# A graph network kernel: segment sums by fp32 one-hot products in place of three bf16 parts, and a ring of 32 blocks

### Which function is being tuned?

```python
def gat_conv(x, src, dst, W, a_src, a_dst, bias):   # 4 layers, src/dst with self loops
    h = (x @ W).reshape(n, H, C)
    e = leaky_relu(alpha_src[src] + alpha_dst[dst], 0.2)
    ex = jnp.exp(e - emax[dst])
    denom = jax.ops.segment_sum(ex, dst, num_segments=n)
    alpha = ex / denom[dst]
    msg = h[src] * alpha[:, :, None]
    return jax.ops.segment_sum(msg, dst, num_segments=n).reshape(n, H * C) + bias
...
# later layers: segment sums of gathered rows, divided by the degree
agg = jax.ops.segment_sum(h[edge_type, col], row, num_segments=n)   # layer 2 (by relation)
agg = jax.ops.segment_sum(x[nbr], tgt, num_segments=n)              # layer 3
agg = jax.ops.segment_sum(h[src], dst, num_segments=n)              # layer 4
```

### Which lines change?

The rows stay fp32. The one-hots are fp32, each chunk's rows are multiplied once as fp32 by the fp32 one-hot, and the weights (and the ones that count edges) are fp32 too, with 4 columns instead of 12 for the weights. ScalarE has no part in a sweep any more, VectorE makes one-hots and weighs, and the splitting of the weights and the sum over their parts go away. The attention ring is 32 blocks instead of 28. The rest of the diff renames buffers that shared space with the parts.

```diff
--- before.py
+++ after.py
@@ -47,10 +47,10 @@
 ACC = G * D
 
 
-COLUMNS = ((D, 0), (3 * HEADS, ACC), (1, ACC), (3 * HEADS, 0))
+COLUMNS = ((D, 0), (HEADS, ACC), (1, ACC), (3 * HEADS, 0))
 TO_ACC, TO_WEIGHTS, TO_COUNT, TO_SCORES = range(4)
 BESIDE = 26
-HELD = 28
+HELD = 32
 WIDE = D + 2 * HEADS
 TRIO = 3
 
...
@@ -902,50 +902,20 @@
 
 def sweep_vector(k, dve, rows, label, blocks, weigh):
     nc, slots = k.nc, len(rows)
-    steps = 2 if weigh else 1
-
-    def last_part(n):
-
-        dve.wait_ge(k.rounded.sem, k.rounded.at(2 * n + 2))
-        nc.vector.tensor_tensor(k.parts[n % 2][:, 2, :], rows[n % slots][:, :], k.parts[n % 2][:, 1, :],
-                                ALU.subtract).then_inc(k.marks_ready.sem, 1)
-
     for n in range(blocks):
         i = slice(n * B, (n + 1) * B)
         if n >= 2:
             dve.wait_ge(k.swept.sem, k.swept.at(n - 1))
         nc.vector.tensor_tensor(k.member[n % 2][:, :, :], col(label[:, i], L), row(k.count16[:, 1:L + 1], B),
-                                ALU.is_equal)
+                                ALU.is_equal).then_inc(k.marks_ready.sem, 1)
         if weigh:
             dve.wait_ge(*rows_landed(k, slots, n))
             x = rows[n % slots].rearrange("p (a c) -> p a c", c=C)
             nc.vector.tensor_tensor(x, x, col(flat(k.expo[:, i, :]), C), ALU.mult).then_inc(k.weighed.sem, 1)
-        if n:
-            last_part(n - 1)
-
-        dve.wait_ge(k.rounded.sem, k.rounded.at(2 * n + 1))
-        x = rows[n % slots][:, :]
-        nc.vector.tensor_tensor(x, x, k.parts[n % 2][:, 0, :], ALU.subtract).then_inc(k.weighed.sem, 1)
-    last_part(blocks - 1)
-
-
-def sweep_scalar(k, act, rows, blocks, weigh):
+
+
+def sweep_tensor(k, pe, rows, group, blocks, weigh, count):
     nc, slots = k.nc, len(rows)
-    steps = 2 if weigh else 1
-    for n in range(blocks):
-        if n >= 2:
-            act.wait_ge(k.swept.sem, k.swept.at(n - 1))
-        if weigh:
-            act.wait_ge(k.weighed.sem, k.weighed.at(steps * n + 1))
-        else:
-            act.wait_ge(*rows_landed(k, slots, n))
-        nc.scalar.copy(k.parts[n % 2][:, 0, :], rows[n % slots][:, :]).then_inc(k.rounded.sem, 1)
-        act.wait_ge(k.weighed.sem, k.weighed.at(steps * n + steps))
-        nc.scalar.copy(k.parts[n % 2][:, 1, :], rows[n % slots][:, :]).then_inc(k.rounded.sem, 1)
-
-
-def sweep_tensor(k, pe, rows, group, blocks, weigh, count):
-    nc = k.nc
     for n in range(7):
         nc.tensor.matmul(k.ps[:, 512 * n:512 * (n + 1)], k.zeros[:, 0:P], k.zeros[:, :], start=True, stop=False,
                          skip_group_check=True)
@@ -956,21 +926,22 @@
         if weigh or count:
             p = 32 * (TO_WEIGHTS if weigh else TO_COUNT)
             pe.reg_load(k.sum_regs, group[p:p + 1, i:i + B])
-            to_sum = [pe.snap(r, min_val=ACC, max_val=ACC + (G - 1) * 3 * HEADS) for r in k.sum_regs]
+            to_sum = [pe.snap(r, min_val=ACC, max_val=ACC + (G - 1) * HEADS) for r in k.sum_regs]
         pe.wait_ge(k.marks_ready.sem, k.marks_ready.at(n + 1))
+        if weigh:
+            pe.wait_ge(k.weighed.sem, k.weighed.at(n + 1))
+        else:
+            pe.wait_ge(*rows_landed(k, slots, n))
         for b in range(B):
             one = k.member[n % 2][:, b, :]
-            for part in range(3):
-                last = nc.tensor.matmul(k.ps[0:L, bass.ds(to_acc[b], D)], one,
-                                        k.parts[n % 2][:, part, b * D:(b + 1) * D], start=False, stop=False,
-                                        skip_group_check=True)
+            last = nc.tensor.matmul(k.ps[0:L, bass.ds(to_acc[b], D)], one, rows[n % slots][:, b * D:(b + 1) * D],
+                                    start=False, stop=False, skip_group_check=True)
             if weigh:
-                last = nc.tensor.matmul(k.ps[0:L, bass.ds(to_sum[b], 3 * HEADS)], one,
-                                        k.share[:, (i + b) * 3 * HEADS:(i + b + 1) * 3 * HEADS], start=False,
-                                        stop=False, skip_group_check=True)
+                last = nc.tensor.matmul(k.ps[0:L, bass.ds(to_sum[b], HEADS)], one, k.expo[:, i + b, :],
+                                        start=False, stop=False, skip_group_check=True)
             if count:
-                last = nc.tensor.matmul(k.ps[0:L, bass.ds(to_sum[b], 1)], one, k.one16[:, 0:1], start=False,
-                                        stop=False, skip_group_check=True)
+                last = nc.tensor.matmul(k.ps[0:L, bass.ds(to_sum[b], 1)], one, k.one32[:, 0:1],
+                                        start=False, stop=False, skip_group_check=True)
         last.then_inc(k.swept.sem, 1)
 
 
@@ -979,8 +950,8 @@
     slots = len(rows)
     k.swept.base += blocks
     k.marks_ready.base += blocks
-    k.rounded.base += 2 * blocks
-    k.weighed.base += (2 if weigh else 1) * blocks
+    if weigh:
+        k.weighed.base += blocks
     for h in range(slots):
         k.gathered[h].base += 16 * B * len(range(h, blocks, slots))
 
...
@@ -1020,15 +987,6 @@
 
 
 TRIOS = -(-G // TRIO)
-
-
-def total(k, do):
-
-    nc = k.nc
-    do(nc.vector.tensor_reduce(k.r100[:, :].rearrange("p (g e) -> p g e", e=HEADS),
-                               k.ps[0:L, ACC:ACC + G * 3 * HEADS].rearrange("p (g n e) -> p g e n", n=3, e=HEADS),
-                               AX.X, ALU.add))
-    do(nc.vector.reciprocal(k.r100[:, :], k.r100[:, :]))
 
 
 def attention_layer(k, i):
@@ -1087,7 +1045,6 @@
             for n in range(2):
                 last = nc.scalar.activation(k.s_tmp[n], k.s_tmp[n], ACT.Exp)
             last.then_inc(k.act_done.sem, 1)
-            sweep_scalar(k, act, k.held, blocks, True)
 
         @block.vector
         def _(dve):
@@ -1105,7 +1062,7 @@
                 nc.vector.tensor_copy(flat(k.h[:, trio(q), :]), result(q, size(q))).then_inc(k.taken.sem, 1)
 
             if i:
-                total(k, lambda ins: ch(dve, ins))
+                ch(dve, nc.vector.reciprocal(k.r100[:, :], k.ps[0:L, ACC:ACC + G * HEADS]))
                 for q in range(3):
                     norm(q)
             for q in range(TRIOS):
@@ -1330,10 +1287,6 @@
     ch(dve, nc.vector.tensor_copy(k.expo[:, :, :].rearrange("p (r j) e -> p e j r", j=4), back[:, :, :, 0:ROWS]))
     dve.sem_inc(k.dve_done.sem, 1)
 
-    ch(dve, nc.vector.tensor_copy(k.spare, k.expo))
-    in_parts = k.share[:, :].rearrange("p (c n e) -> p c n e", n=3, e=HEADS)
-    thirds(k, k.spare, [in_parts[:, :, n, :] for n in range(3)], lambda ins: ch(dve, ins))
-
 
 def scores_in_parts(k, do):
 
...
@@ -1584,8 +1537,7 @@
 
         k.y = sb("y", [L, G, D])
         k.r25, k.r100, k.degree = sb("r25", [L, G]), sb("r100", [L, G * HEADS]), sb("degree", [L, G])
-        k.member = [sb(f"member{u}", [P, B, L], BF16) for u in range(2)]
-        k.parts = [sb(f"parts{u}", [P, 3, B * D], BF16) for u in range(2)]
+        k.member = [sb(f"member{u}", [P, B, L]) for u in range(2)]
 
         with ExitStack() as attending:
             k.h = sb("h", [L, G, D + 2 * HEADS], F32, attending)
@@ -1593,19 +1545,18 @@
             k.scores_own = sb("scores_own", [L, G * 3 * HEADS], BF16, attending)
             k.small_scores = sb("small_scores", [L, G * HEADS], F32, attending)
             k.held = [sb(f"held{h}", [P, B * D], F32, attending) for h in range(HELD)]
-            k.share = sb("share", [P, KD * 3 * HEADS], BF16, attending)
-            k.work = k.share[:, :].bitcast(F32)
-            k.xt = [k.parts[u][:, :, :].rearrange("p n f -> p (n f)").bitcast(F32)[:, 0:TRIO * L] for u in range(2)]
+            k.work = sb("work", [P, HEADS * RL], F32, attending)
+            k.xt = [k.member[u][:, :, :].rearrange("p b l -> p (b l)")[:, 0:TRIO * L] for u in range(2)]
             k.ends, k.carry = sb("ends", [ROWS, 3, HEADS], F32, attending), sb("carry", [ROWS, 12], F32, attending)
             k.carry_row = sb("carry_row", [HEADS, 3, ROWS + 2], F32, attending)
 
             both = sb("score", [P, 2 * KD * HEADS], F32, attending)
             k.score_src, k.score_own = (both[:, KD * HEADS * n:KD * HEADS * (n + 1)].rearrange(
                 "p (c e) -> p c e", e=HEADS) for n in range(2))
-            k.expo, k.spare = k.score_src, k.score_own
+            k.expo = k.score_src
 
             k.candidates = k.work[:, 0:BODY * G * HEADS].rearrange("p (b x) -> p b x", b=BODY)
-            k.group_hot = flat(k.member[0][:, :, :])[:, 0:BODY * G].rearrange("p (b g) -> p b g", g=G)
+            k.group_hot = flat(k.member[0][:, :, :]).bitcast(BF16)[:, 0:BODY * G].rearrange("p (b g) -> p b g", g=G)
             k.places, k.place_hot = ([flat(x[:, :, :]).bitcast(BF16)[:, u * BODY * P:(u + 1) * BODY * P]
                                       for u in range(2)] for x in (k.h, k.y))
 
@@ -1618,7 +1569,7 @@
             k.s_src, k.s_own = rows_of(in_y, 0, HEADS), rows_of(in_h, 0, HEADS)
             k.s_tmp = [rows_of(in_y, wide, 2), rows_of(in_h, wide, 2)]
             k.s_fwd = rows_of(both, 0, HEADS)
```

(13 more changed lines are left out.)

### What did one profiled run look like?

One profiled execution on the slowest core, in us unless ns is written; L12 is line 12 of the kernel. 1 busy time (PEld: TensorE's weight loads), 2 busy tenths in 40 slices (PEclk: granted clock), 3 DMA queues, 4 the chain that ended last, 5 costly groups with the idle time before them and its releaser, 6 DMA issues. The chain is left out here.

```text
span 6205.0 us, 78465 instructions
## 1 busy us (share of the span) xinstructions
PE 2675.5 (43%) x23434; PEld 2246.1 (36%) x23442; DVE 3816.8 (62%) x5497; ACT 1037.7 (17%) x1685; POOL 3965.0 (64%) x3569
## 2 busy tenths in 40 slices
PE   5666565444446344544446344243331222313332
PEld 4322222443445344543445344223331222313332
DVE  7799898686659766686658766523335333343334
ACT  1710000002220122102220022101110111211112
POOL 3577575477737776477737777027772777547772
PEclk9988688665556555665556555565555555555555
DMA  0000000331124212331124212121112111211121
GB/s 7 0 1 1 1 1 5 97 96 44 46 42 125 56 46 41 83 98 44 46 37 127 59 46 43 37 81 48 48 49 29 48 48 48 33 35 48 49 49 28
DMA packets 184252, 290.24 MB, mean 47 GB/s; under 512 B 64474, under 2 KB 121418, under 8 KB 184058
## 3 DMA queue, kind: packets, MB, share of 16 engines
q0 software_dynamic: 109824, 199.76, 16.3%
q1 hardware_dynamic: 74234, 87.80, 4.2%
HBM read 261.84 MB, written 25.06 MB: 46 GB/s over the span
## 5 line engine op out<-in xcount | busy, mean ns | idle before, releaser
L891 POOL DMA_INDIRECT held<-table,tsrc x1760 | 1934.0, 1099 | 839.0 <-issue 529.1
L964 PE MATMUL ps<-parts,member 128*125 128x128 bf16 x9096 | 1309.9, 324 | 2075.6 <-DVE parts L910 2075.2
L964 PEld LDWEIGHTS ps<-parts,member 128*125 128x125 bf16 x9096 | 1240.9, 228 | 2117.7 <-issue 2117.4
L928 DVE TENSOR_TENSOR rows_of<-rows_of,parts 128x1024 f32<-128x1024 f32 x159 | 197.3, 1241 | 1199.2 <-ACT parts L942 1199.2
L891 POOL DMA_INDIRECT rows_of<-table_rel,skind x416 | 442.2, 1063 | 403.4 <-SPq L993 276.9
L1241 PE MATMUL ps<-scores_src,y 125*128 125x100 bf16 x5376 | 475.7, 261 | 372.6 <-DVE y L1186 372.6
L891 POOL DMA_INDIRECT rows_of<-table,tsrc x440 | 467.0, 1061 | 260.6 <-issue 132.0
L917 DVE TENSOR_TENSOR member<-tloc,count 128x1000 bf16<-128x1000 f16 x220 | 266.8, 1213 | 527.4 <-PE ps L968 527.2
L891 POOL DMA_INDIRECT rows_of<-table,sdst x416 | 442.4, 1063 | 223.9 <-issue 126.5
L1241 PEld LDWEIGHTS ps<-scores_src,y 125*128 125x128 bf16 x5376 | 426.0, 125 | 387.2 <-issue 289.9
L446 POOL DMA_INDIRECT by_source<-at_pair,at_row x400 | 474.5, 1186 | 139.7 <-issue 121.3
(11 more groups left out here) (296 smaller groups left out, 4832.5 us busy)
## 6 DMA issues: line engine op xcount, KB each, us to landing
h<-place_list SPq DMA_DIRECT2D x112, 500.0 KB
held<-table,tsrc POOLq DMA_INDIRECT x1760, 2.9
table_rel<-stage SPq DMA_DIRECT2D x50, 250.0 KB
rows_of<-table,tsrc POOLq DMA_INDIRECT x440
rows_of<-table_rel,skind POOLq DMA_INDIRECT x416
rows_of<-table,sdst POOLq DMA_INDIRECT x416
by_source<-at_pair,at_row POOLq DMA_INDIRECT x400, 2.6
table<-h SPq DMA_DIRECT2D x32, 187.5 KB
```

The costliest lines, as they stand in the source:

```text
L891: nc.gpsimd.indirect_dma_start(rows[n % slots][:, b * D:(b + 1) * D], None, table, bass.IndirectOffsetOnAxis(ap=index[:, n * B + b:n * B + ...
L964: last = nc.tensor.matmul(k.ps[0:L, bass.ds(to_acc[b], D)], one, k.parts[n % 2][:, part, b * D:(b + 1) * D], start=False, stop=False, skip ...
```

### How fast was the old version?

| | |
|---|---|
| median of 3 runs | 6192.68 us |
| profiled execution, its own time | 6206.65 us |
| its span | 6205.0 us |
| TensorE products, busy | 2675.5 us (43%) |
| TensorE weight loads, busy | 2246.1 us (36%) |
| VectorE busy | 3816.8 us (62%) |
| ScalarE busy | 1037.7 us (17%) |
| GpSimd busy | 3965.0 us (64%) |
| DMA | 290.24 MB, mean 47 GB/s |
| mean granted TensorE clock | 0.606 of full speed |

### What did the forecast say?

The prediction took attention sweeps to be bound by TensorE and VectorE taking turns, and the three later aggregations by gathers. 6193 us less 190 (sweeps) and 130 (gathers) gave about 5870 us, 8 in 10 between 5760 and 6030.

### What happened to the run time?

The kernel now needs 5.6% less time.

The kernel after takes 5911.94 us, median of 4 runs (5871.24, 5820.35, 5952.65 and 5959.16), against 6192.84 us for the kernel before (6192.25 to 6193.77). The ratio is given as 0.9439 with a 95% interval of 0.9369 to 0.9509; it rests on the two shorter runs alone, and the quotient of the medians is 0.955. All of the interval is faster.

The account below looks back on a forecast made before the run.

Parts of the forecast that it names:

- the attention sweeps are set by two engines taking turns, and not by the gathers: Attention sweeps: TensorE idles 3.67 us while VectorE works, then multiplies 3.4 us; 7.1 us times 55 blocks, about 390 us a layer.
- the gain of this is 48 us a layer, about 190 us in all: Attention layers: each ends some 12 us behind its last gather, 48 us less, times four, about 190 us.
- fp32 products, in halves of about 213 or 107 ns, take 6.8 or 3.4 us a block: Attention sweeps: 16 fp32 products per block, each in two halves, take 6.8 us at 1.2 GHz or 3.4 us at 2.4.
- unbroken TensorE work should lift the clock: Attention sweeps: the granted clock is 0.5 while TensorE is half idle; work without gaps should raise it.
- What the clock costs: Whole kernel: with loads and products overlapping but the low clock throughout, about 6100 us.
- fewer VectorE operations make the gathers quicker, 130 us in all: Gathers in attention and aggregations: 0.5 us less per block over 159 and about 150 blocks, 130 us.
- The reason given, that an operation starts just as the gather ends: Gathers: about one per block lasts 1 us longer, where a VectorE operation starts just as it ends.
- The strongest way to slower: Attention sweeps: fp32 loads and products don't overlap, clock stays low; 10 us per block, 6850 us in all; slower given 0.05.
- the sum: Whole kernel: 6193 us less 190 for attention sweeps and 130 for gathers, about 5870 us.

### Why was the prediction right?

The forecast was 5870 us, between 5760 and 6030; the median is 5911.94 us and the profiled span 5869.7 us. The main cause of the outcome is that VectorE has two operations per block in the attention sweeps instead of four, and one instead of three in the aggregations. The bf16 kernel with nothing but VectorE's two subtractions taken out in attention (ScalarE casts all three parts from the same rows, so the splitting is left out) took 5964.3 us beside 6200.3 and ended its attention at 3677.8 us, against 3921.7 before and 3659.5 with the change. Fewer operations do two things. TensorE and VectorE no longer wait for each other, so a sweep ends 15 us behind its last gather instead of 58 to 61 (where the clock is high, see below). And fewer gathers start while VectorE is at work, so GpSimd issues the 440 gathers of a layer in 584 us instead of 616 (591 in the one layer at the low clock).

- *That the attention sweeps are set by two engines taking turns, and not by the gathers:* right. Before, a block took 7.1 us, of which TensorE waited 3.67. Reordering VectorE's steps in the bf16 kernel brought a block to 4.6 us and the tail from 61 to 16.5 us. Putting the turns back into the fp32 kernel, with one buffer of one-hots, gave 9.55 us a block and 6593 us in all.
- *That the gain of this is 48 us a layer, about 190 us in all, because the products of a block, 6.8 or 3.4 us, are shorter than the 10 to 11 us of its gathers at either clock:* right at the high clock and wrong at the low one. A sweep starts with about half of the layer's gathers done. 55 blocks of 6.76 us take 372 us, longer than the 321 us in which the rest of the gathers are issued, so the backlog isn't used up at the low clock. In three layers of the profiled execution the tail shrank by 43 to 47 us. The fourth ran at the low clock throughout: its sweep took 372 us, its tail was 51.5 us, and only 7 us were won. The term came to 139 us.
- *That fp32 products, in halves of about 213 or 107 ns, take 6.8 or 3.4 us a block:* right at the low clock, 6.76 us (473 products in 100 us), and close at the high one, about 3.7. They cost TensorE about twice the time of the bf16 ones at the low clock (6.76 against 3.4 us a block), and bring nothing by themselves; they are how VectorE's and ScalarE's work goes away.
- *That unbroken TensorE work should lift the clock:* only partly right. In layers 1 to 3 the granted clock rose to 1.0 within 2 us of the sweep's start, held for about 150 us, and fell to 0.5 in TensorE's first wait for gathers, of 3.9 to 5.7 us. In layer 4 TensorE was 100% busy for more than 300 us at 0.50. An execution of the kernel with nearly idle VectorE in the aggregations, whose attention code is the same, had layers 1, 3 and 4 at the low clock. What decides it stays open. The Trainium skill, page "TensorE: Matmul & The Clock Gate", section "What's actually happening", has the clock released once TensorE has been busy for a while; the first three layers agree and the fourth does not.
- *What the clock costs:* the prediction put the kernel with the low clock throughout at about 6100 us. From the first gather of one layer to that of the next it is 668 to 669 us at the low clock (two layers of the kernel with nearly idle aggregations) and 622 to 624 at the high one, 45 us less. The profiled execution had one low layer and 5870 us, so four would give about 6000, an estimate. The four runs, 5820 to 5959 us, have mean clocks of 0.655, 0.646, 0.617 and 0.619, and their steps are of the size that none, one, three and three layers at the low clock would give (45 us each); the execution with three low layers had a mean of 0.620. Of the four only the 5871 us run was seen layer by layer, so that this is the whole spread is not shown. The kernel with bf16 products and two VectorE operations, which has only 3.4 us of products a block to hide at the low clock, spread over 9 us.
- *That fewer VectorE operations make the gathers quicker, 130 us in all:* right in kind, and mis-sized: it was 184 us (123 in attention, 61 in the aggregations). The working was off as well, since 0.5 us over 159 and 150 blocks is 155 us and not 130. The reason given, that an operation starts just as the gather ends, was wrong. A gather that starts while a VectorE operation with both inputs in SBUF runs ends 0.82 us after that operation's end. With VectorE nearly idle the gathers of the aggregations came to 1.25 us each and the end 78 us earlier.
- *The strongest way to slower, loads and products that don't overlap:* it did not come. At the low clock weight loads and products of fp32 were both busy 100% of the time, one product each 211 ns, so they overlap as those of bf16 do.

That the sum met the profiled span within 1 us is luck: 51 us too much for the sweeps stand against 54 too little for the gathers, and the 13 us of other gains that the sum had not are about the 12 us by which the profiled span before, 6205, lies above the median that the sum started from. Which layers got the high clock had no part in the sum either, and by the four runs it moves the time by up to 139 us.

The Trainium skill, page "SBUF — State Buffer", section "SBUF: two separate sides", says that VectorE and GpSimd share a port pair, which the one that starts first holds for its whole instruction while the other waits, and that a VectorE operation with two inputs in SBUF takes it only against a GpSimd operation that reads SBUF. The gathers agree with that if issuing an indirect gather counts as such a read: all 278 that started beside a running TENSOR_TENSOR of two SBUF inputs waited for its end, and none of 400 beside one with an input in PSUM or beside a reduction did. The same section reports an earlier probe in which such operations did not hold up a DMA issued from GpSimd; here they held up indirect gathers, 1.65 us for 0.95, and the measurement decides. No run here looks into the port itself.

### What carries over to other kernels?

When GpSimd issues many small indirect transfers, count the VectorE operations beside them that read two tensors in SBUF: each one that is running when a gather starts delays it to 0.82 us past its own end. A schedule that keeps VectorE busy with them can lose in the gathers nearly all that it wins in overlap (45 us won and 42 given back in the reordered bf16 kernel). Reductions and operations with an input in PSUM did no such harm here. Look for work to take off VectorE, even at the price of doubling TensorE's, and check that TensorE fits into the pace of the gathers at its low clock too. A sweep that keeps up only at the high clock has, by these runs, a time that changes from run to run.

### What did the runs show of the hardware that was not expected?

- A VectorE operation with both inputs in SBUF (1.2 us long in the sweeps), whose output is fp32 or bf16 alike, delays an indirect gather that starts beside it to 0.82 us after its own end (417 of 417 such gathers in the kernel before were longer than 1.05 us). Reductions of up to 3 us and operations of 1.8 to 2.3 us with an input in PSUM did not (0 of 403). One input is not always harmless: beside fp32 to bf16 casts from SBUF to SBUF on VectorE, 4 of 4 gathers were delayed. ScalarE casts of 1.04 us ran beside gathers without a trace of it: in the kernel with bf16 products and two VectorE operations, 260 gathers started beside a cast and no VectorE operation, and none took over 0.96 us.
- How long the gathers of a block are delayed depends on when in the gather's 1.25 us VectorE's operation begins. It waits for TensorE, and TensorE for the gathers, so the loop holds this phase nearly fixed. In the two aggregations of the kernel after where TensorE takes 6.8 us a block, it begins about 0.93 us after a gather's start (median), and one gather a block takes about 1.7 us, 101 of 856 over 1.2 us. In the one where TensorE takes 3.4 us it begins 0.28 us after, and 10 of 416 took over 1.2 us. That the waits fix the phase is argued from the order of the steps.
- TensorE at 100% busy with fp32 products kept a granted clock of 0.50 for more than 300 us in one layer, while the same code had 1.0 for 150 us in the layer before.
